# A selective state-space stage: the driving term made by ScalarE scaling and TensorE transposes, scans of 1024 columns, C spread by DMA

## The chip, the cores and the metric

The kernel runs on one core of one Trainium2 chip. The metric is device time in microseconds (us) of one execution, 2279.58 before the change (median of three runs, 2276.42 to 2282.91).

## What is computed

A decoder of two layers over x of 32 sequences x 128 tokens x 128 features, all in float32: causal attention, cross-attention, mixture of experts; then a Mamba block, cross-attention, gated experts; after each one a residual sum and a layer norm. The change is in the Mamba block alone. Its reference, with 256 inner channels d and 16 states n:

```python
xz = einsum('bld,ed->bel', hidden_states, in_proj_w); x, z = split(xz, 2, axis=1)
x = silu(conv1d(x, 4 taps, per channel) + conv_b)
x_dbl = einsum('bdl,kd->bkl', x, x_proj_w)            # 64 rows dt_in, 16 rows Bm, 16 rows Cm
delta = softplus(einsum('brl,dr->bdl', dt_in, dt_proj_w) + dt_proj_b)
A = -exp(A_log)
dA = exp(einsum('bdl,dn->lbdn', delta, A))
dBu = einsum('bdl,bnl,bdl->lbdn', delta, Bm, x)
# over l:  h = dA * h + dBu;   y = einsum('bdn,bn->bd', h, c)
y = (y + x * D) * silu(z);   out = einsum('bdl,od->blo', y, out_proj_w)
```

## The kernel before, in words

Six stages run one after the other. The engines are programmed by hand: each has its own list of instructions, kept in step by counting semaphores (`wait_ge`, `then_inc`). Some counts begin with a credit. `mamba` (from L1495) is the fourth stage. It takes the 32 sequences in 8 groups of 4 (`G`), so a row holds 512 columns (4 sequences x 128 tokens); the partitions hold 128 of the 256 channels, in `TD` = 2 blocks t. `run` issues the front of group 0, then the groups; while group g is scanned, the front of group h = g + 1 and the tail of group g - 1 are laced into the same steps.

The front makes u, z, delta and delta u of a group: on TensorE `entry` (L1597) multiplies weights by the group's columns into one of two ring banks of PSUM, and ScalarE takes each entry out in the order in0, in1, z0, z1, dt, bc, delta0, delta1; VectorE does three convolution taps for each channel block (`tap`, L1780) and, with ScalarE and GpSimd, the softplus (L1803 to L1816). B and C are split into three bf16 parts whose sum is the f32 value (`high`, `mid`, `rest2`), kept in `parts`.

The scan has `U` = 32 units per group: 16 states x 2 channel blocks, each 128x512. For unit m:
- TensorE spreads row n of B over all partitions into a PSUM bank with a matmul by a broadcast one-hot column (`broadcast_b`, L1623), and row n of C likewise once for both blocks (`broadcast_c`, L1630); ScalarE copies the latter to SBUF (`copy_c`, L1743).
- VectorE multiplies that bank by delta u, in place (`drive_unit`, L1823 to L1827).
- ScalarE makes exp(-A delta) with a scale per partition, 127 of 128 columns of each sequence, the first column staying zero, so that one scan runs over four sequences (L1756).
- VectorE scans (`scan_unit`, L1829 to L1834).
- GpSimd multiplies state by C (L1584), and TensorE adds that into a sum bank with a matmul by the identity (`sum_state`, L1635). The sum bank begins with D u (L1666).

After 32 units VectorE multiplies the sum by silu(z) (`gated_output`, L1836), TensorE projects out (`project_out`, L1641), and the normalisation follows (`tail_dve_variance`, L63; `tail_dve_norm`, L79; `tail_pe`, `tail_act`); SP stores the rows (`sp_stage`).

Of the kernel before, what the change touches and what calls it, by code (L numbers as in the profile page):

```python
# [13 lines left out]
F32 = mybir.dt.float32  # L14
# [6 lines left out]
P = 128  # L21
# [1473 lines left out]
def mamba(c, nc, stage):  # L1495
# [3 lines left out]

# [5 lines left out]
    U = NS * TD  # L1512
    R, RD, RR, RC = 4, 8, 8, 4
    BC = 2 * NS
    LOG_EXP = "natural_log_exp_and_others"
    ENTRIES = ["in0", "in1", "z0", "z1", "dt", "bc", "delta0", "delta1"]
    NE = len(ENTRIES)
    padded = sb("m_padded", [P, TD, G, P + KC - 1])
    conv, u = sb("m_conv", [P, TD, W]), sb("m_u", [P, TD, W])
    z, gate = sb("m_z", [P, TD, W]), sb("m_gate", [P, TD, W])  # L1520
    dt_in = sb("m_dt_in", [P, W])
    bc, rest, rest2 = sb("m_bc", [3 * BC, W]), sb("m_rest", [3 * BC, W]), sb("m_rest2", [3 * BC, W])
    high, mid = sb("m_high", [3 * BC, W], BF16), sb("m_mid", [3 * BC, W], BF16)
    parts = sb("m_parts", [P, W], BF16)
    exp_v, one_plus = sb("m_exp_v", [P, TD, W]), sb("m_one_plus", [P, TD, W])
    lost, log_part = exp_v, one_plus
    positive = sb("m_positive", [P, TD, W])
    delta, du = sb("m_delta", [P, TD, W]), sb("m_du", [P, TD, W])
    minus_a, diagonal = sb("m_minus_a", [P, TD, NS]), sb("m_diagonal", [P, TD, P])
    decay, state = sb("m_decay", [P, RD, W]), sb("m_state", [P, R, W])  # L1530
    c_wide = sb("m_c_wide", [P, RC, W])
    read = sb("m_read", [P, RR, W])
    y = sb("m_y", [P, TD, W])

    zeros_set, a_exp, setup_done = sem("m_zeros_set"), sem("m_a_exp"), sem("m_setup_done")
    ring_done, ring_free = sem("m_ring_done"), sem("m_ring_free")
    conv_done, gate_done, u_done = sem("m_conv_done"), sem("m_gate_done"), sem("m_u_done")
    rest_done, mid_done, rest2_done, parts_ready = sem("m_rest_done"), sem("m_mid_done"), sem("m_rest2_done"), sem("m_parts_ready")
    abs_done, exp_v_done, one_plus_done = sem("m_abs_done"), sem("m_exp_v_done"), sem("m_one_plus_done")
    log_done, lost_done, linear_done = sem("m_log_done"), sem("m_lost_done"), sem("m_linear_done")  # L1540
    delta_done = sem("m_delta_done")
    b_done, c_done, c_copied = sem("m_b_done"), sem("m_c_done"), sem("m_c_copied")
    decay_done, drive_done, scanned = sem("m_decay_done"), sem("m_drive_done"), sem("m_scanned")
    read_done, summed, y_ready = sem("m_read_done"), sem("m_summed"), sem("m_y_ready")
    out_done = sem("m_out_done")
    drive_bank, c_bank = [bank(0), bank(1)], bank(2)
    ring_bank, sum_bank = [bank(3), bank(6)], [bank(4), bank(5)]
# [17 lines left out]
    with nc.Block() as block:  # L1565
        @block.sync
        def _(sp):
            sp_stage(c, sp)

        @block.gpsimd  # L1570
        def _(pool):
# [5 lines left out]

            def group(g, h, tail):
                for m in range(U):
                    n = m // TD  # L1580
                    pool.wait_ge(scanned, g * U + (m + 1 + RD))
                    pool.wait_ge(c_copied, g * NS + (n + 2))
                    pool.wait_ge(summed, g * U + (m + 1))
                    pool.tensor_tensor(read[:, m % RR, :], state[:, m % R, :], c_wide[:, n % RC, :], ALU.mult).then_inc(read_done, 1)  # L1584
                    if m == 5 and tail is not None:
                        tail_pool(c, pool, tail + n0)
                    if m == 28 and h is not None:
                        add_linear(h)

            for buffer in (padded, decay, dt_in, parts):  # L1590
                last = pool.memset(buffer[:], 0.0)
# [4 lines left out]
        def _(pe):  # L1596
            def entry(h, name, products):  # L1597

                pe.wait_ge(ring_free, number(h, name) + 1)
                out = ring_bank[ENTRIES.index(name) % 2]  # L1600
                for i, (rows, weights, operand) in enumerate(products):
                    last = pe.matmul(out[0:rows, :], weights, operand, start=(i == 0), stop=(i == len(products) - 1))
                last.then_inc(ring_done, 1)

            def front_step(h, n):
                if n == 0:
# [10 lines left out]
                if n == 9:  # L1617
                    pe.wait_ge(ring_free, number(h, "dt") + 3)
# [470 lines left out]
```

## Time and profile before

| what | us |
|---|---|
| median of 3 runs | 2279.58 (2276.42 to 2282.91) |
| the profiled execution's own time | 2276.59 |
| its span in the profile | 2274.8 |
| the state-space stage, from clearing its buffers to the copy of the last normalised group | 1042.06 to 1716.66 |
| busy over the whole span | TensorE 1756.3, VectorE 1620.8, ScalarE 1142.6, GpSimd 971.4 |

The profile names engines PE (TensorE, matmuls), PEld (its weight loads), DVE (VectorE), ACT (ScalarE), POOL (GpSimd) and SP (SyncE, which issues the DMAs). A row of a timeline gives start and duration in us, engine, line of the kernel, operation, output<-inputs, how many were merged, and in brackets how long the engine had been idle and what released it. A row of the groups gives line, engine, operation, tiles, shapes, count, then busy us and mean ns of one, then idle time of the engine just before them. An f32 matmul stands as two records. A window's row gives the busy time of each engine in a stretch, and the clock granted to TensorE as a share of its full 2.4 GHz. The end of a record is not the pace: records of one engine overlap by some 0.1 us.

### The profile page before, as it was taken

The numbers are of one execution on the slowest core, as the hardware profiler recorded it, in microseconds if no ns is written. First come the engines' busy times: TensorE is split into PE (matmuls) and PEld (weight loads), VectorE is DVE, ScalarE is ACT, GpSimd is POOL, SyncE is SP. The second block draws the span as 40 slices with busy tenths as digits, with TensorE's granted clock in tenths as the row PEclk, the third lists the DMA queues.
The fourth block names the chain that finished last, engine by engine and source line by source line (L and its number), as shares of the span: only waits on it lengthen the run. The fifth ranks groups of instructions, "written<-read, shape, count | busy, mean of one in ns | idle before, by whom it ended". The sixth has DMA issues, their size and how long they took to land. (4 is left out here: it accounts for less than half of the span.)

```text
span 2274.8 us, 35130 instructions
## 1 busy us (share of the span) xinstructions
PE 1756.3 (77%) x11227; PEld 1084.4 (48%) x11330; DVE 1620.8 (71%) x2494; ACT 1142.6 (50%) x1855; POOL 971.4 (43%) x783
## 2 busy tenths in 40 slices
PE   6999999996587766585777877777776988688887
PEld 5777777774355555573222332332324666333332
DVE  3555555554999962664989988898895996555555
ACT  4555555553678763003665565565543765223332
POOL 1222222222366764001656656666564665022233
PEclk9999999998578767796989899898897998799999
DMA  3000000000000000000000000000001100000000
GB/s 121 16 10 9 14 14 14 9 15 11 6 11 8 12 7 14 10 18 9 1 5 0 5 5 0 5 5 5 0 5 45 33 34 15 0 5 9 5 9 9
DMA packets 26086, 30.00 MB, mean 13 GB/s; under 512 B 4807, under 2 KB 17556, under 8 KB 25876
## 3 DMA queue, kind: packets, MB, share of 16 engines
q1 hardware_dynamic: 26004, 28.95, 3.8%
q8 instruction: 47, 0.77, 0.1%
q14 instruction: 35, 0.29, 0.0%
HBM read 14.26 MB, written 2.10 MB: 7 GB/s over the span
## 5 line engine op out<-in xcount | busy, mean ns | idle before, releaser
L1584 POOL TENSOR_TENSOR m_read<-m_state,m_c_wide 128x512 f32<-128x512 f32 x256 | 362.4, 1416 | 240.4 <-DVE m_state L1833 226.0
L1833 DVE TENSOR_TENSOR_SCAN m_state<-m_decay,psum 128x512 f32<-128x512 f32 x256 | 312.2, 1220 | 12.4 <-issue 0.5
L1638 PE MATMUL psum<-m_read,w_ident 128*128 128x512 f32 x512 | 293.1, 661 | 24.6 <-POOL m_read L1584 18.0
L218 POOL TENSOR_TENSOR probs<-probs,row_inv 128x512 f32<-128x512 f32 x128 | 130.3, 1039 | 386.5 <-DVE row_inv L426 386.5
L415 DVE TENSOR_REDUCE row_max<-psum 128x4 f32<-128x512 f32 x128 | 87.8, 686 | 200.3 <-PE psum L264 200.1
L770 PE MATMUL psum<-w_ident,s_probs 128*77 128x128 f32 x1024 | 173.9, 315 | 42.7 <-POOL s_probs L652 31.3
L1826 DVE TENSOR_TENSOR psum<-psum,m_du 128x512 f32<-128x512 f32 x256 | 175.1, 684 | 42.0 <-PE psum L1627 40.2
L652 POOL TENSOR_TENSOR s_probs<-s_probs,s_row_inv 128x1232 f32<-128x1232 f32 x64 | 143.8, 2247 | 116.1 <-DVE s_row_inv L996 115.9
L1627 PE MATMUL psum<-m_parts,part_rows 128*128 128x512 bf16 x247 | 104.4, 428 | 100.1 <-DVE m_state L1833 99.1
L893 ACT ACTIVATE s_probsT<-psum 77x512 f32<-77x512 f32 x256 | 143.6, 588 | 75.3 <-PE psum L770 74.3
L770 PEld LDWEIGHTS psum<-w_ident,s_probs 128*77 128x77 f32 x1024 | 132.3, 169 | 95.6 <-issue 38.9
L1756 ACT ACTIVATE m_decay<-m_delta,m_minus_a 128x508 f32<-128x508 f32 x256 | 169.4, 714 | 4.3 <-DVE m_delta L1816 4.0
L359 ACT ACTIVATE probs<-probs 128x512 f32<-128x512 f32 x128 | 80.7, 631 | 155.3 <-DVE probs L417 155.3
L1746 ACT ACTIVATE m_c_wide<-psum 128x512 f32<-128x512 f32 x128 | 76.6, 598 | 153.1 <-PE psum L1632 150.0
L1638 PEld LDWEIGHTS psum<-m_read,w_ident 128*128 128x128 f32 x512 | 107.2, 214 | 95.1 <-POOL m_read L1584 50.3
L1627 PEld LDWEIGHTS psum<-m_parts,part_rows 128*128 128x128 bf16 x256 | 26.3, 103 | 253.7 <-DVE m_state L1833 219.6
L98 POOL TENSOR_TENSOR rstd<-var_eps,w_minus_half 128x4 f32<-128x4 f32 x48 | 48.6, 1012 | 207.0 <-DVE var_eps L76 168.0
L1438 DVE SCALAR_TENSOR_TENSOR f_scaled<-psum,xT_all 128x512 f32<-128x512 f32 x64 | 44.2, 691 | 108.2 <-PE psum L1144 85.6
L1340 POOL TENSOR_TENSOR f_expert_sum<-f_expert_sum,f_product 128x512 f32<-128x512 f32 x56 | 71.0, 1268 | 103.1 <-DVE f_product L1464 103.1
L1421 ACT ACTIVATE f_hidden<-psum,w_f_b 128x512 f32<-128x512 f32 x64 | 44.0, 687 | 137.4 <-PE psum L1369 106.4
L961 DVE TENSOR_REDUCE s_row_max<-psum 128x16 f32<-128x1232 f32 x64 | 91.4, 1428 | 27.5 <-PE psum L726 27.4
L115 ACT ACTIVATE xT_all<-psum 128x512 f32 (+1 forms) x40 | 23.8, 596 | 148.1 <-PE psum L107 147.6
(248 smaller groups left out, 4167.1 us busy)
## 6 DMA issues: line engine op xcount, KB each, us to landing
x_all<-ys SPq DMA_DIRECT2D x40, 256.0 KB, 2.3
ctxTs<-in_ctxT SPq DMA_DIRECT2D x16, 154.0 KB, 2.2
xTs<-in_xT SPq DMA_DIRECT2D x8, 256.0 KB, 2.7
xs<-in_x SPq DMA_DIRECT2D x8, 256.0 KB, 2.7
s_xT<-xT_all SPq DMA_DIRECT2D x8, 256.0 KB, 3.4
out<-ys SPq DMA_DIRECT2D x8, 256.0 KB, 2.3
w_f_w<-in_f_w SPq DMA_DIRECT2D x3, 512.0 KB
s_mask_int<-in_mask SPq DMA_DIRECT2D x1, 1232.0 KB, 6.0
```

The source lines that it names most:

```text
L218: pool.tensor_tensor(probs[:, q % 4, :, :], probs[:, q % 4, :, :], row_inv[:, q % 4, :].unsqueeze(2).broadcast_to([P, 4, P]), ALU.mult).th ...
L415: dve.tensor_reduce(row_max[:, half, :], src, X, ALU.max)
L652: pool.tensor_tensor(probs[:, j, :, :], probs[:, j, :, :], inverse, ALU.mult).then_inc(normed, 1)
L770: last = pe.transpose(out[0:SC, m * P:(m + 1) * P], probs[:, (j - TURN) % G, k * HC + m, :], c.w["ident"][:, :])
L893: act.activation(probsT[0:SC, (j - TURN) % 2, k * HC:(k + 1) * HC, :], src, ACT.Copy).then_inc(ring_free, 1)
L961: dve.tensor_reduce(largest, score_banks, X, ALU.max)
L1584: pool.tensor_tensor(read[:, m % RR, :], state[:, m % R, :], c_wide[:, n % RC, :], ALU.mult).then_inc(read_done, 1)
L1627: pe.matmul(drive_bank[m % 2][:, :], c.part_rows[:, n:n + 1].broadcast_to([P, P]), parts[:, :], start=True, stop=True).then_inc(b_done, 1)
L1638: pe.matmul(sum_bank[t][:, :], c.w["ident"][:, :], read[:, m % RR, :], start=False, stop=(n == NS - 1)).then_inc(summed, 1)
L1756: act.activation(by_sequence(decay[:, m % RD, :])[:, :, 1:], by_sequence(delta[:, t, :])[:, :, 1:], ACT.Exp, scale=minus_a[:, t, n:n + 1]) ...
L1826: dve.tensor_tensor(drive_bank[m % 2][:, :], drive_bank[m % 2][:, :], du[:, m % TD, :], ALU.mult).then_inc(drive_done, 1)
L1833: dve.tensor_tensor_scan(state[:, m % R, :], decay[:, m % RD, :], drive_bank[m % 2][:, :], 0.0, ALU.mult, ALU.add).then_inc(scanned, 1)
```

## The change

A unit is now a pair: 8 states x one sequence x one channel block, 1024 columns, and a group has 16 units (block of states and pair of sequences, `k // 4`; sequence in the pair, `k // 2 % 2`; channel block, `k % 2`). One scan runs over the 8 states of one sequence.
- Delta u is turned by TensorE (tokens on the partitions), copied to SBUF by ScalarE (`duT`), and scaled there by B of one state as a scale per partition (`products`: 64 activations of 128x256 per group); TensorE turns each product back into two PSUM banks (`drive`: 8 transposes per unit). The matmuls that spread B and C, VectorE's multiplication, the copies of C and the three-part split go.
- C goes to DRAM once per group and comes back in four loads spread over all partitions.
- GpSimd multiplies in place in the ring of states; the sum is made by 8 matmuls of 128 columns per unit.
- Decays are made per state for two sequences (64 activations of 128x254 per group), a block of 16 ahead.
- The front is in0, dbc (dt, B and C in one), delta0, delta1, z0, z1 through one ring bank; in1, B turned and delta u turned share the output bank. gate and u now use one activation table between two loads.

The diff, cut to its core:

```diff
-    U = NS * TD
-    R, RD, RR, RC = 4, 8, 8, 4
+    U = 4 * G
+    NB = NS // 2
+    R = 4
+    ENTRIES = ["in0", "dbc", "delta0", "delta1", "z0", "z1"]
...
+    duT = sb("m_duT", [P, G, TD, P])
+    product = sb("m_product", [P, 2, NB, TD, P])
+    decay, state = sb("m_decay", [P, 2, TD, 2, NB, P]), sb("m_state", [P, R, NB, P])
+    c_wide = sb("m_c_wide", [P, 4, NB, 2 * P])
+    DECAY_CREDIT, SCAN_CREDIT, DRIVE_CREDIT = 1, 5, 1
+    DECAYS = TD * NB
...
+            def load_c(g, block, former):
+                if block == 0:
+                    sp.wait_ge(c_stored, (g + 2) * 16)
+                    sp.sem_inc(c_seen, 1)
+                if former:
+                    sp.wait_ge(read_done, g * U + (4 * block + 4 - U + R))
+                sp.dma_start(c_wide[:, block, :, :],
+                             c_dram[states(block), block // 2 * 2 * P:(block // 2 + 1) * 2 * P].partition_broadcast(P))\
+                    .then_inc(c_loaded[block], 16)
...
+            def read_unit(g, k):
+                block, j, t = parts_of(k)
+                pool.wait_ge(scanned, g * U + (k + 1 + SCAN_CREDIT))
+                if k % 4 == 0:
+                    pool.wait_ge(c_loaded[block], (g + 1) * 16)
+                pool.tensor_tensor(state[:, k % R, :, :], state[:, k % R, :, :], c_wide[:, block, :, j * P:(j + 1) * P],
+                                   ALU.mult).then_inc(read_done, 1)
...
+            def front_step(h, k, former):
+                if k == 0:
+                    entry(h, "in0", [(P, c.w["m_in"][:, 0:P], columns_of(c, h))])
+                    if former:
+                        pe.wait_ge(duT_copied, h * 2)
+                    pe.matmul(late_bank[:, :], c.w["m_in"][:, P:2 * P], columns_of(c, h), start=True, stop=True)\
+                        .then_inc(in1_done, 1)
+                if k == 4:
+                    pe.wait_ge(u_done, h * TD + TD)
+                    entry(h, "dbc", [(DR + 2 * NS, c.w["m_x_proj"][:, t, :], u[:, t, :]) for t in range(TD)])
                 for t in range(TD):
+                    if k == 5 + t:
+                        pe.wait_ge(ring_free, number(h, "dbc") + 2)
+                        entry(h, f"delta{t}", [(P, c.w["m_dt"][0:DR, t * P:(t + 1) * P], dbc[0:DR, :])])
+                    if k == 8 + t:
                         entry(h, f"z{t}", [(P, c.w["m_in"][:, (TD + t) * P:(TD + t + 1) * P], columns_of(c, h))])
...
+                if k == 11:
+                    turn_du(h, 0, former)
+                if k == 14:
+                    turn_du(h, 1, former)
...
+            def drive(g, k):
+                t = k % 2
+                pe.wait_ge(scanned, g * U + (k - 1 + SCAN_CREDIT))
+                pe.wait_ge(product_done, g * (U // 2) + (k // 2 + 1))
+                for n in range(NB):
+                    last = pe.transpose(drive_banks(k)[:, n // 4, n % 4 * P:(n % 4 + 1) * P],
+                                        product[:, k // 2 % 2, n, t, :], c.w["ident"][:, :])
+                last.then_inc(drive_done, 1)
...
+            def sum_state(g, k):
+                pe.wait_ge(read_done, g * U + (k + 1 + R))
+                for n in range(NB):
+                    last = pe.matmul(sums(k), c.w["ident"][:, :], state[:, k % R, n, :],
+                                     start=False, stop=(k % 8 == 7 and n == NB - 1))
+                last.then_inc(summed, 1)
...
+                for k in range(U):
+                    if k + 1 < U:
+                        drive(g, k + 1)
+                    elif h is not None:
+                        drive(h, 0)
+                    if k >= 2:
+                        sum_state(g, k - 2)
+                    elif tail is not None:
+                        sum_state(tail, U - 2 + k)
+                    if k in (0, 2):
+                        skip(g, k // 2)
+                    if h is not None:
+                        front_step(h, k, True)
+                    if k == 3 and tail is not None:
+                        project_out(tail, h is not None)
+                    if k == 7 and tail is not None:
                         tail_pe(c, pe, tail + n0, c.y_bank)
...
+            def decays(g, block, which):
+                act.wait_ge(delta_done, g + 1)
+                act.wait_ge(scanned, g * U + (4 * block - 4 + SCAN_CREDIT))
+                for i in which:
+                    t, n = i // NB, i % NB
+                    at = states(block).start + n
+                    act.activation(decay[:, block % 2, t, :, n, 1:], by_sequence(delta[:, t, :])[:, pair(block), 1:],
+                                   ACT.Exp, scale=minus_a[:, t, at:at + 1]).then_inc(decay_done, 1)
+            def products(g, q, which, former):
+                block, j = q // 2, 2 * (q // 4) + q % 2
+                if former:
+                    act.wait_ge(drive_done, g * U + (2 * q - 2 + DRIVE_CREDIT))
+                act.wait_ge(duT_copied, g * 2 + (block // 2 + 1))
+                for n in which:
+                    at = states(block).start + n
+                    last = act.activation(product[:, q % 2, n, :, :], duT[:, j, :, :], ACT.Copy, scale=bT[:, j, at:at + 1])
+                if n == NB - 1:
+                    last.then_inc(product_done, 1)
...
+                    which = (range(6), range(6, 11), range(11, 16), ())[k % 4]
+                    if k < 12 and which:
+                        decays(g, k // 4 + 1, which)
+                    if k < 14:
+                        products(g, k // 2 + 1, range(4 * (k % 2), 4 * (k % 2) + 4), k >= 2 or tail is not None)
+                    if k == 3:
+                        act.wait_ge(y_ready, g * 2 + 2)
                         act.activation(gate[:, :, :], z[:, :, :], ACT.Silu).then_inc(gate_done, 1)
                         if h is None:
                             act.preload_act_table_set(LOG_EXP)
+                    if k == 8 and tail is not None:
+                        tail_act(c, act, tail + n0, c.y_bank)
                     if h is not None:
+                        front_step(h, k, True)
+                    if k == 13 and h is not None:
+                        take_b(h, True)
+                    if k >= 14 and h is not None:
+                        products(h, 0, range(4 * (k % 2), 4 * (k % 2) + 4), True)
+                    if k >= 12 and which and h is not None:
+                        decays(h, 0, which)
...
+            def scan_unit(g, k):
+                block, j, t = parts_of(k)
+                dve.wait_ge(decay_done, g * (4 * DECAYS) + (block * DECAYS + (t + 1) * NB + DECAY_CREDIT))
+                dve.wait_ge(drive_done, g * U + (k + 1 + DRIVE_CREDIT))
+                dve.wait_ge(summed, g * U + (k + 1))
+                dve.tensor_tensor_scan(state[:, k % R, :, :].rearrange("p n t -> p (n t)"),
+                                       decay[:, block % 2, t, j, :, :].rearrange("p n t -> p (n t)"),
+                                       drive_banks(k).rearrange("p q t -> p (q t)"), 0.0,
                                        ALU.mult, ALU.add).then_inc(scanned, 1)
...
+            def gated_output(g, p):
+                dve.wait_ge(summed, g * U + (8 * p + 8 + R))
+                if p == 0:
+                    dve.wait_ge(gate_done, g + 1)
+                    dve.wait_ge(out_done, g + 1)
...
+                for k in range(U):
+                    if k == 11 and h is not None:
                         make_delta(h)
+                        make_du(h)
+                    scan_unit(g, k)
+                    if tail is not None:
+                        tail_step(tail, k)
                     if h is not None:
+                        front_step(h, k, True)
+                    if k == 12:
+                        gated_output(g, 0)
```

In VectorE's `tail_step` the second half of the gated output is at k = 1, variance at k = 4, normalisation at k = 6; in its `front_step` the taps are at k = 1 (two) and k = 2, the softplus at k = 8. ScalarE's `front_step` takes in0 and in1 at k = 0, makes u at k = 3 behind `conv_done`, and takes dbc at 4, delta0 and delta1 at 5 and 6, z0 and z1 at 8 and 9, turned B at 10, turned delta u at 12 and 15.

## Rows read from the trace of the kernel before

**Rows 1.** Windows: us, busy us (instructions) of each engine, PEclk, DMA share, GB/s.
```profile
1234.50:1313.00 78.50, 59.71 (x149) 23.61 (x151) 72.48 (x91) 47.60 (x75) 48.84 (x34) 0.88 0.01 3
...
1077.60:1636.40 558.80, 416.27 (x1051) 162.66 (x1069) 506.70 (x628) 335.61 (x524) 343.57 (x237) 0.92 0.01 3
```
**Rows 2.** Groups of instructions by line and shape, 1234 to 1312.5 us, one group of sequences.
```profile
L1833 DVE TENSOR_TENSOR_SCAN m_state<-m_decay,psum 128x512 f32<-128x512 f32 x32 | 39.0, 1220 | 1.1
...
L1826 DVE TENSOR_TENSOR psum<-psum,m_du 128x512 f32<-128x512 f32 x32 | 21.9, 686 | 4.8 <-PE psum L1627 4.7
L1756 ACT ACTIVATE m_decay<-m_delta,m_minus_a 128x508 f32<-128x508 f32 x32 | 21.2, 715 | 0.0
...
L1746 ACT ACTIVATE m_c_wide<-psum 128x512 f32<-128x512 f32 x16 | 9.6, 599 | 17.1 <-PE psum L1632 16.8 <-remote 0.3
...
L1788 DVE SCALAR_TENSOR_TENSOR m_conv<-m_padded,w_m_conv,m_conv 128x512 f32<-128x512 f32 x6 | 4.4, 726 | 0.0
...
L1842 DVE TENSOR_TENSOR m_y<-psum,m_gate 128x512 f32<-128x512 f32 x2 | 1.3, 672 | 0.0
```
**Rows 3.** Timeline of VectorE: the first scans of groups 0 and 7, and the last.
```profile
1077.58 1.22 DVE L1833 TENSOR_TENSOR_SCAN m_state<-m_decay,psum 128x512 f32<-128x512 f32 x1
...
1636.42 1.22 DVE L1833 TENSOR_TENSOR_SCAN m_state<-m_decay,psum 128x512 f32<-128x512 f32 x1
...
1703.64 1.22 DVE L1833 TENSOR_TENSOR_SCAN m_state<-m_decay,psum 128x512 f32<-128x512 f32 x1
```
**Rows 4.** Groups by shape over the whole span: one of VectorE, one of GpSimd.
```profile
L1124 DVE TENSOR_SCALAR e_r_chosen<-e_r_rank 128x256 f32<-128x256 f32 x1 | 0.3, 294 | 0.1
...
L1575 POOL TENSOR_TENSOR m_positive<-m_positive,m_exp_v 128x1024 f32<-128x1024 f32 x8 | 18.8, 2345 | 24.3 <-DVE m_exp_v L1809 24.3
```
**Rows 5.** ScalarE: a pair of decays in the timeline; groups by shape, whole span.
```profile
1236.65 1.31 ACT L1756 ACTIVATE m_decay<-m_delta,m_minus_a 128x508 f32<-128x508 f32 x2
...
L1708 ACT ACT_TABLE_LOAD x8 | 10.3, 1283 | 0.1
...
L1708 ACT ACTIVATE m_u<-m_conv 128x512 f32<-128x512 f32 x16 | 10.1, 631 | 16.2 <-DVE m_conv L1788 16.2
...
L1763 ACT ACTIVATE m_gate<-m_z 128x1024 f32<-128x1024 f32 x8 | 8.5, 1058 | 0.1
...
L1736 ACT ACTIVATE m_parts<-m_mid 32x512 bf16<-32x512 bf16 x8 | 5.0, 629 | 0.1
```
**Rows 6.** Timeline of TensorE, 1390 to 1475 us: bursts at full clock.
```profile
1394.67 1.88 PE L1602 MATMUL psum<-xT_all,w_m_in 128*128 x4
...
1400.09 1.95 PE L1648 MATMUL psum<-w_m_out,m_y 128*128 128x128 f32 x16
...
1428.60 0.60 PE L107 MATMUL psum<-w_ident,ys 128*128 128x128 f32 x4
```
**Rows 7.** DMA issues: output<-input, count, KB each, median us to landing.
```profile
s_mask_int<-in_mask SPq DMA_DIRECT2D x1, 1232.0 KB, 6.0
```
**Rows 8.** TensorE after an idle stretch (timeline); windows there and in the cross-attention stage.
```profile
1459.84 0.61 PE L1632 MATMUL psum<-m_parts,part_rows 128*128 128x512 bf16 x1 [4.49 <-ACT m_c_wide L1746]
...
1460.66 1.92 PE L1638 MATMUL psum<-m_read,w_ident 128*128 128x512 f32 x2
...
1466.27 1.02 PE L1638 MATMUL psum<-m_read,w_ident 128*128 128x512 f32 x2
...
1459.84:1466.05 6.21, 6.21 (x10) 2.60 (x11) 4.91 (x7) 1.15 (x2) 4.24 (x3) 0.55 0.00 0
...
560.00:900.00 340.00, 239.96 (x2091) 171.15 (x2092) 277.48 (x343) 231.74 (x341) 202.94 (x165) 0.73 0.03 10
```
**Rows 9.** Timeline before the first scan: clearing a buffer, and the first delta.
```profile
1042.96 3.51 POOL L1591 MEMSET m_decay<- 128x4096 f32 x1
...
1074.23 1.23 DVE L1816 TENSOR_TENSOR m_delta<-m_positive,m_one_plus 128x1024 f32<-128x1024 f32 x1 [2.46 <-POOL m_positive L1575]
```

More of the change, by code:

```diff
@@ L1576, in add_linear @@
                     .then_inc(linear_done, 1)
-            def group(g, h, tail):
[L1579 to L1585, printed above, removed]
+            def read_unit(g, k):
[5 more added lines that the diff above has]
+                                   ALU.mult).then_inc(read_done, 1)
+            def group(g, h, tail):
+                for k in range(U):
+                    read_unit(g, k)
+                    if k == 4 and tail is not None:
                         tail_pool(c, pool, tail + n0)
-                    if m == 28 and h is not None:
+                    if k == 9 and h is not None:
                         add_linear(h)
-            for buffer in (padded, decay, dt_in, parts):
+            for buffer in (padded, decay):
                 last = pool.memset(buffer[:], 0.0)
@@ L1641, in project_out @@
-            def project_out(g):
-                pe.wait_ge(y_ready, g * TD + 4)
+                if k == 10:
+                    if former:
+                        pe.wait_ge(c.yT_copied, h + n0)
+                    for j in range(G):
+                        last = pe.matmul(late_bank[:, j * NS:(j + 1) * NS], dbc[BROW:BROW + NS, j * P:(j + 1) * P],
+                                         c.w["ident"][BROW:BROW + NS, BROW:BROW + NS], start=True, stop=True)
+                    last.then_inc(bT_turned, 1)
@@ L1718, in front_step @@
[L1718 to L1719 removed]
+                if k == 4:
+                    src = taken(h, "dbc")
+                    act.wait_ge(c_stored, (h + 1) * 16)
+                    if former:
+                        act.wait_ge(c_loaded[3], h * 16)
+                    act.activation(dbc[:, :], src[0:DR + 2 * NS, :], ACT.Copy).then_inc(ring_free, 1)
+                for t in range(TD):
+                    if k == 5 + t:
                         src = taken(h, f"delta{t}")
@@ new lines, in take_b @@
+            def take_b(h, former):
+                act.wait_ge(bT_copied, h + 1)
+                if former:
+                    act.wait_ge(product_done, h * (U // 2))
+                act.activation(bT[:, :, :], bT_next[:, :, :], ACT.Copy).then_inc(bT_taken, 1)
+                act.wait_ge(bT_taken, h + 1)
+            def front(h):
+                for k in range(U):
+                    front_step(h, k, False)
+                take_b(h, False)
+                decays(h, 0, range(DECAYS))
+                products(h, 0, range(NB), False)
```

346 lines of the change are left out of this document (152 added, 194 removed).

## The prediction, made before the changed kernel was run

> **What bounds the kernel now.** I read the windows of the state-space stage first: from its first scan to the first scan of the last group, 558.8 us, VectorE is busy for 506.7 and no other engine for more than 416; ScalarE has 335.6, GpSimd 343.6 [rows 1]. Then the groups of instructions of one group of sequences: its 32 scans take 39.0 us of VectorE and the 32 multiplications of B by delta u, done in place in PSUM, another 21.9; with taps and the layer norm VectorE is filled, and its idle time is small (4.8 us, most before the multiplication) [rows 2]. Last the timeline, for the pace: first scans at 1077.58 and, seven groups later, 1636.42, so (1636.42 - 1077.58) / 7 = 79.8 us a group; the last group, without a next front beside it, takes 67.2 to its last scan at 1703.64 [rows 3]. VectorE is the bound, and ScalarE has slack.
>
> The sum is made against the profiled execution, 2276.59 us (span 2274.8, and 1.8 around it); it lies 3.0 below the median shown. Over 0.3%, some 7 us, counts as a change.
>
> **The change, part by part.**
>
> *VectorE.* The 32 multiplications go. 32 scans of 512 become 16 of 1024. No row has a scan of 1024: doubled whole it costs 2.44 us; with the fixed part counted once (no more than the 0.294 us of a whole VectorE operation of 256 columns [rows 4]) at least 2.15. I take 2.3, in the middle. So 16 x 2.3 = 37 us, and with what was there besides (72.5 busy [rows 1] - 39.0 - 21.9 = 11.6, up to 15 as successive records overlap) about 50 us of a group. VectorE stops being the bound.
>
> *ScalarE.* Decays: 64 of 254 elements in place of 32 of 508. A pair of 508 ends 1.31 us after it starts, each lasting 0.715, so one follows the other at 0.60 [rows 2, 5]. An element costs (1058 - 631) / 512 = 0.834 ns [rows 5], so 254 fewer leave 0.60 - 0.21 = 0.39. Products (new): 64 copies of 128x256 with a scale per partition. Not in the trace: below, a copy without such a scale, 0.599 [rows 2] - 0.21 for 256 columns fewer - 0.11 overlap = 0.28; above, a decay's 0.715 - 0.21 with no overlap, 0.50. I take 0.40, by the decay, which has the same operands and memories. Together 64 x 0.39 + 64 x 0.40 = 51 us. The rest: 47.6 busy [rows 1] - 32 x 0.60 - 16 x 0.49 for copies of C, which go, = 20.6; off go two of four table loads at 1.28, since gate and u now share one, and six copies of the split at 0.5 to 0.63 [rows 5], on come two copies of turned delta u at 0.5 and two of B: 15. ScalarE's work is 66 us a group, and it runs in order.
>
> The Trainium skill, "ScalarE: Activation LUTs", section "Rules for kernel authors", says to do a multiplication on VectorE and not on ScalarE, which speaks against this change. The trace agrees as far as it goes: a 128x256 operation with a constant took VectorE 0.294 us [rows 4], and there the products would be 64 x 0.29 = 19 us on an engine with some 30 us free.
>
> *TensorE.* At full clock four transposes take 0.60 and 16 records of 128 columns 1.95; four records of 512 take 1.88 [rows 6]. So per unit: drive, 8 transposes, 0.9; sum, 8 products by the identity in two records each, 1.8; 16 units 43 us. In0, in1, dt with B and C, delta and z are 0.86 per weight block: 7; skip terms 2.2, output 1.9, turns of delta u and B 1.3: 56 us. Less than ScalarE's 66, but in series with it, below.
>
> *GpSimd.* 16 multiplications of 1024, in place. The one of that size takes 2.35 [rows 4]: 38, plus 2.35 and 1.0 as before: 41 us, hidden behind ScalarE; without that cover a unit's read would end 2.4 us after its scan, where the sum runs two units later.
>
> *SP and DMA.* Per group one store of C (32 KB) and four loads of 1 MB spread over the partitions. The nearest row, 1232 KB so spread, landed in 6.0 us [rows 7]; rows of 1 KB may make it twice that. Block 3 is asked for as a group starts and used at its unit 12; the others once the block before is read, a dozen units ahead. A unit is over 4 us, so even 12 us is hidden. On SP's queue the store of the former group's rows stands behind the store of C; nothing in this stage waits for the one but the next normalisation, a group later.
>
> *Waits between ScalarE and TensorE: what is late next.* TensorE's step k issues drive(k+1), sum(k-2), then its front entry. For odd k, drive(k+1) waits for the products that ScalarE finishes in its own step k; and ScalarE, directly behind these products, takes the front entry of the same step. So it stands while TensorE does drive 0.9, sum 1.8, entry 0.9 and two hand-overs: 4.0 us (a hand-over is put at 0.2, an estimate: the burst of four transposes outlasts four of the sixteen records' pace by 0.60 - 4 x 0.12 = 0.1 [rows 6], and a signal comes on top), at k = 5 (delta0) and k = 9 (z1). Walked in the same way, from the last products on:
> - k=0 (in0): TensorE needs two drives, two sums, skip, in0, 7.7 us; ScalarE has 6 decays and 4 products, 4.0: waits 3.7.
> - k=3 (u): the former group's unit 15 is summed in TensorE's step 1, after step 1's products; VectorE stands at the gated output for it, then does y 0.7, two taps of both blocks 2.6, a scan 2.3, the third tap 1.3 [rows 2]: 9.7 after those products, ScalarE needs 7.4: 2.3 to 2.7.
> - k=4 (dt, B, C): behind drive(4), sum, output, drive(5), sum: 1.9. k=8 (z0): 1.8. k=12 (turned delta u): 2.0. k=15: 0.7.
>
> Sum of waits 20.5; a group takes 66 + 20.5 = 86.5 us at full clock.
>
> *TensorE's clock.* Each of these waits mirrors an idle TensorE: from its even step's end to the next products it has nothing, some 4 us before k = 1, 5, 7, 9, 11 and 13. After 4.49 us idle the trace shows matmuls of 512 at twice their time (1.92 for two against 1.02) for the next 6.2 us, at a granted clock of 0.55, nearly all at 1.2 GHz [rows 8]. A resumed stretch (drive, sum, entry) is 3.6 us at 2.4 GHz; at half clock up to 7.2, so up to 3.2 more in each of six, and nothing where the clock holds. The cross-attention stage, with many transposes and a TensorE that waits often, had 0.73 over 340 us [rows 8]; I take 2.4 each: 14.5. A group: 101 us, with ends at 86.5 and 106.
>
> *Ends of the stage.* Before the first scan: the delta at 1074.23 led to a scan 3.35 later. Now come delta u 1.2, two turns with copies 2.4, B 0.4, 16 decays 6.3, 8 products 3.2, drive 1.9: 15.4. Clearing twice the decay buffer adds 3.5 [rows 9], dropping two small buffers takes 1.2, merging dt with B and C about 1.5. Net +13. The first group has no former one to finish: 6 us shorter, 95. The last group has no front: ScalarE 48 x 0.39 + 56 x 0.40 + 4 = 45, drain of units 14 and 15 6.4, waits 3.6: 55 against 67.2, -12. The read and sum of the last unit are 2 longer.
>
> **Sum.** 13 + (95 - 79.8) + 6 x (101 - 79.8) - 12 + 2 = +145. 2276.6 + 145 = 2422 us.
>
> **The rivals.**
> A, the clock holds at 2.4 GHz (sums of f32 between the transposes keep it up): 86.5 a group, 80.5 the first: 13 + 0.7 + 40.2 - 13 + 2 = +43, 2320. For it: the stage now has 0.92 [rows 1]; against: idle stretches that long already cost clock, and these are six a group.
> B, the clock stays low for most of the stage: then even steps double too, TensorE's 56 become over 100, and eight pairs of steps at 14.4 us make 115 a group: 13 + 29 + 211 - 6 + 2 = +249, 2526. For it: the 0.73.
> C, faster: ScalarE's queue alone sets the pace, because the waits on front entries fall beside its work. The place is the odd steps; were entries ready when the products end, a group would be 66 and some 3 of block edges, 69 (first 67): 13 - 13 - 65 - 14 + 2 = -77, 2200. It decides once the waits together are under 13.8 us (79.8 - 66). Against: at k = 5 and 9 alone they are 8 by order of issue. Products at 0.28 would take 7.7 off and leave a group still near 79, so that by itself is no change.
>
> **How the numbers follow.** My forecast 0.51, A 0.22, B 0.10, C 0.13; 0.04 is for a balance near zero, half of it within 0.3%. Slower 0.51 + 0.22 + 0.10 + 0.02 = 0.85, no change 0.02, faster 0.13. The range 2300 to 2500 holds the forecast and A, with the ends of the products' price (64 x 0.1 us, some 50 us either way over eight groups, half of it met by the waits) and of the clock (86.5 to 106 a group); B and C are left out.
>
> **What would show it.** After: ScalarE's products near 0.5 us each, one per 0.40, its busy time about 66 a group, and idle time of ScalarE before delta, z, in0 and dbc, released by TensorE, of 20 us a group or more; VectorE idle, waiting for TensorE's drive; TensorE at a granted clock near 0.7 to 0.8. A group from first scan to first scan of about 101. I am wrong if ScalarE is over 90% busy in the stage, if its products start under 0.3 us apart, or if TensorE never idles 3 us.

## The result, and the profile after

The changed kernel takes 2425.60 us (median of four runs, 2420.16 to 2428.19) against 2281.24 for the kernel before beside it: a ratio of 1.0632, 95% interval 1.0606 to 1.0659. It is slower by 6%, 3.6 us above the forecast and inside its range. Its profiled execution took 2426.64 us, 150.05 more than the one of before.

First the windows of the kernel after (span us, busy us and instructions of each engine, PEclk, DMA share, GB/s): seven groups from first scan to first scan, one group, and the stretch from the start of the stage to its first scan.

```profile
1103.00:1787.60 684.60, 492.12 (x3043) 442.70 (x3055) 380.39 (x280) 465.02 (x1057) 291.07 (x125) 0.84 0.14 44
1292.23:1391.13 98.90, 71.38 (x446) 64.29 (x448) 55.21 (x43) 66.51 (x152) 41.73 (x18) 0.85 0.14 46
1049.30:1103.00 53.70, 20.32 (x42) 9.02 (x43) 15.21 (x14) 27.37 (x53) 10.17 (x3) 0.53 0.24 79
```

Against [rows 1] VectorE has fallen from 91% busy to 56%, and no engine has taken its place: the busiest, TensorE, is at 72% in the group, ScalarE at 67%. A group takes 98.9 us, and nothing in it is full. Such a stage is bound by what waits on what. The first scans of groups 0 and 7 and the last scan, from VectorE's timeline, answer to [rows 3]:

```profile
1102.97 2.29 DVE L1943 TENSOR_TENSOR_SCAN m_state<-m_decay,psum 128x1024 f32<-128x1024 f32 x1 [15.67 <-PE psum L1711]
...
1787.57 2.29 DVE L1943 TENSOR_TENSOR_SCAN m_state<-m_decay,psum 128x1024 f32<-128x1024 f32 x1 [4.04 <-PE psum L1711]
...
1845.14 2.29 DVE L1943 TENSOR_TENSOR_SCAN m_state<-m_decay,psum 128x1024 f32<-128x1024 f32 x1 [0.38 <-PE psum L1711]
```

The groups of instructions of that one group (busy us, mean ns, idle time before and its releaser) answer to [rows 2]:

```profile
L1943 DVE TENSOR_TENSOR_SCAN m_state<-m_decay,psum 128x1024 f32<-128x1024 f32 x17 | 38.7, 2283 | 28.7 <-PE psum L1711 24.4 <-ACT m_decay L1839 3.8 <-issue 0.5
L1635 POOL TENSOR_TENSOR m_state<-m_state,m_c_wide 128x1024 f32<-128x1024 f32 x16 | 38.4, 2403 | 57.1 <-DVE m_state L1943 57.1
L1839 ACT ACTIVATE m_decay<-m_delta,m_minus_a 128x254 f32<-128x254 f32 x65 | 27.1, 498 | 0.0
L1850 ACT ACTIVATE m_product<-m_duT,m_bT 128x256 f32<-128x256 f32 x64 | 26.9, 498 | 0.0
...
L1711 PE MATMUL psum<-w_ident,m_product 128*128 128x128 f32 x128 | 21.1, 319 | 27.4 <-ACT m_product L1850 25.2 <-DVE m_state L1943 2.2
...
L1907 DVE SCALAR_TENSOR_TENSOR m_conv<-m_padded,w_m_conv,m_conv 128x512 f32<-128x512 f32 x6 | 6.3, 1093 | 0.1
```

VectorE's scan waits 24.4 us for TensorE's drive (L1711), and the drive waits 25.2 us for ScalarE's products (L1850). What ScalarE waits for in the same group is in its list of waits (total us, times, longest):

```profile
ACT m_z L1817 <- PE psum L1657: 8.3, 2, 5.5
ACT m_u L1796 <- DVE m_conv L1907: 7.5, 1, 7.5
ACT m_conv L1808 <- PE psum L1657: 5.5, 1, 5.5
ACT m_conv L1782 <- PE psum L1657: 5.2, 1, 5.2
ACT m_duT L1828 <- PE psum L1673: 4.6, 1, 4.6
ACT m_dbc L1803 <- PE psum L1657: 0.9, 1, 0.9
```

It waits for TensorE's front entries (L1657, L1673) and for u, 32.0 us in all: 66.5 busy + 32.0 = 98.5 of the 98.9. Busy and idle time of any engine add up to the group, so this sum alone proves nothing; that these waits set the pace is shown by e1 below. The two engines wait for each other in turn. TensorE's timeline around one such exchange shows the clock:

```profile
1332.38 1.97 PE L1711 MATMUL psum<-w_ident,m_product 128*128 128x128 f32 x8 [4.42 <-ACT m_product L1850]
1334.14 2.55 PE L1726 MATMUL psum<-m_state,w_ident 128*128 128x128 f32 x16
1336.62 1.12 PE L1657 MATMUL psum<-m_dbc,w_m_dt 64*128 64x512 f32 x2
1337.67 1.10 PE L1711 MATMUL psum<-w_ident,m_product 128*128 128x128 f32 x8
1338.61 1.95 PE L1726 MATMUL psum<-m_state,w_ident 128*128 128x128 f32 x16
```

After 4.42 us idle eight transposes take 1.97 us; 5 us later the same eight take 1.10. And the entry (L1657), for which ScalarE stands, comes behind drive and sum.

Where the 150 us went: the start of the stage took 18.1 longer (53.7 from the table load to the first scan, 35.5 before); the first group 90.6 against the mean of 79.8 before, +10.8 (the first group of before itself took 77.6); groups 1 to 6 took 99.0 on average, against the same mean 6 x 19.2 = +115; the last 57.6 against 67.2, -9.6; the end, from the last scan on, +3.7. That is 138. The other 12 lie outside the stage, in code that the change leaves alone, 7 ahead of it and 5 behind: the window from 900 to 1042 us has a granted clock of 0.78 here and 0.81 before. Among the profiled runs below that window shows 0.77 to 0.81, and the stage begins anywhere from 1036.3 us (e3) to 1051.6 (e4), so a total carries up to 15 us that no edit made; the groups are the safer comparison. The medians differ by 144.

### The profile page after: what moved, and what is told of

Read it like the earlier page. It is cut to its first block and busy times, and to the rows that moved or that the text cites. A ratio compares the mean times of both kernels' runs of the same rounds, so it can differ in the third digit from the quotient of the medians.

```text
span 2424.7 us, 39071 instructions
## 1 busy us (share of the span) xinstructions
PE 1855.5 (77%) x13555; PEld 1414.5 (58%) x13650; DVE 1475.8 (61%) x2094; ACT 1292.4 (53%) x2465; POOL 918.0 (38%) x653
## 5 line engine op out<-in xcount | busy, mean ns | idle before, releaser
L1635 POOL TENSOR_TENSOR m_state<-m_state,m_c_wide 128x1024 f32<-128x1024 f32 x128 | 306.5, 2399 | 435.2 <-DVE m_state L1943 435.2
L1943 DVE TENSOR_TENSOR_SCAN m_state<-m_decay,psum 128x1024 f32<-128x1024 f32 x128 | 291.0, 2282 | 211.9 <-PE psum L1711 186.9
L1711 PE MATMUL psum<-w_ident,m_product 128*128 128x128 f32 x1024 | 171.3, 323 | 209.7 <-ACT m_product L1850 195.2
L1726 PE MATMUL psum<-m_state,w_ident 128*128 128x128 f32 x2048 | 313.3, 319 | 0.0
L1726 PEld LDWEIGHTS psum<-m_state,w_ident 128*128 128x128 f32 x2048 | 304.3, 235 | 0.0
L1711 PEld LDWEIGHTS psum<-w_ident,m_product 128*128 128x128 f32 x1024 | 142.8, 167 | 249.2 <-ACT m_product L1850 174.5
L1850 ACT ACTIVATE m_product<-m_duT,m_bT 128x256 f32<-128x256 f32 x512 | 215.1, 498 | 1.5 <-PE psum L1711 1.5
L1839 ACT ACTIVATE m_decay<-m_delta,m_minus_a 128x254 f32<-128x254 f32 x512 | 213.0, 497 | 5.0 <-DVE m_state L1943 4.6
L86 DVE TENSOR_SCALAR ys<-resid,meanvar,rstd 128x128 f32<-128x128 f32 x192 | 94.5, 554 | 10.2 <-POOL rstd L98 10.2
```

Source lines behind the costliest of these rows:

```text
L86: last = dve.tensor_scalar(c.ys[:, j, :], c.resid[:, j, :], c.meanvar[:, j, 0:1], c.rstd[:, j:j + 1], ALU.subtract, ALU.mult)
L1635: pool.tensor_tensor(state[:, k % R, :, :], state[:, k % R, :, :], c_wide[:, block, :, j * P:(j + 1) * P], ALU.mult).then_inc(read_done, 1)
L1711: last = pe.transpose(drive_banks(k)[:, n // 4, n % 4 * P:(n % 4 + 1) * P], product[:, k // 2 % 2, n, t, :], c.w["ident"][:, :])
L1726: last = pe.matmul(sums(k), c.w["ident"][:, :], state[:, k % R, n, :], start=False, stop=(k % 8 == 7 and n == NB - 1))
L1839: act.activation(decay[:, block % 2, t, :, n, 1:], by_sequence(delta[:, t, :])[:, pair(block), 1:], ACT.Exp, scale=minus_a[:, t, at:at + 1 ...
L1850: last = act.activation(product[:, q % 2, n, :, :], duT[:, j, :, :], ACT.Copy, scale=bT[:, j, at:at + 1])
```

## The experiments

Each is an edit of the changed kernel, shown cut to its core (`...` marks a cut); the numbers of lines move by a few. "Group" is the mean of groups 1 to 6, first scan to first scan. e7 and e8 leave out seven eighths of the product by C.

| run | us, median | ratio to before (95%) | group us |
|---|---|---|---|
| the change | 2425.60 | 1.0632 (1.0606 to 1.0659) | 99.0 |
| e1, entry first | 2265.07 | 0.9937 (0.9915 to 0.9959) | 75.1 |
| e2, TensorE kept busy | 2355.21 | 1.0325 (1.0301 to 1.0348) | 88.8 |
| e4, C loaded twice | 2419.64 | 1.0606 (1.0576 to 1.0636) | 99.0 |
| e5, taps first | 2400.41 | 1.0526 (1.0500 to 1.0551) | 95.6 |
| e15, entry first and taps first | 2224.52 | 0.9747 (0.9725 to 0.9768) | 69.8 |
| e3, products on VectorE | 2423.89 | 1.0642 (1.0608 to 1.0676) | 98.0 |
| e6, e15 and half the products on VectorE | 2358.95 | 1.0345 (1.0321 to 1.0369) | 88.2 |
| e135, e15 and all products on VectorE | 2431.02 | 1.0658 (1.0634 to 1.0682) | 98.3 |
| e7, e3 with short GpSimd work | 2235.83 | 0.9798 (0.9777 to 0.9820) | 73.5 |
| e8, the change with short GpSimd work | 2418.89 | 1.0610 (1.0587 to 1.0633) | 99.0 |
| e9, e15 and z on VectorE | 2224.27 | 0.9754 (0.9722 to 0.9785) | 70.6 |

**e1: the order of issue.**

```diff
                 for k in range(U):
+                    if h is not None:
+                        front_step(h, k, True)
                     if k + 1 < U:
                         drive(g, k + 1)
...
-                    if h is not None:
-                        front_step(h, k, True)
```

> Edit of the changed kernel: TensorE's step issues the next front's entry ahead of the drive and the sum of that step, not behind them. Nothing else is touched. Theory (ScalarE's 66 us of work and TensorE stand in series by order of issue): ScalarE's waits for in0, dt-B-C, delta, z and the turned delta u go from some 25 us of a group to under 5, the wait for u (7.5) stays; a group goes from 99 to 74-80, the time to 2250-2295. Rival 1 (it is TensorE's clock: idle stretches and slow bursts behind them): the bursts stay slow, a group stays at 88 or more, the time over 2345. Rival 2 (ScalarE's queue is simply too long, order does not matter): no change, over 2410.

2265.07 us: two moved lines give back 160 us, and the kernel is 0.6% faster than the one before. One group's window and all of ScalarE's waits in it:

```profile
1243.90:1318.77 74.87, 62.80 (x448) 55.83 (x448) 57.34 (x42) 66.02 (x152) 41.81 (x19) 0.93 0.21 60
```
```profile
ACT m_u L1796 <- DVE m_conv L1907: 5.0, 1, 5.0
ACT m_duT L1828 <- PE psum L1673: 1.9, 1, 1.9
ACT m_conv L1808 <- PE psum L1657: 0.9, 1, 0.9
ACT m_decay L1839 <- DVE m_state L1943: 0.9, 1, 0.9
```

ScalarE's work is what it was, 66.0; its waits fell from 32.0 to 8.7, and 66.0 + 8.7 is 74.7 of the group's 74.9. The wait for u, expected to stay at 7.5, fell to 5.0 as well. Rival 1, the clock alone, had over 2345, rival 2 over 2410: both fall. TensorE's clock rose with it, from 0.85 to 0.93, without an edit aimed at it: its longest idle stretch in the group is 2.83 us, where the change has five of 3.26 to 5.21. So part of the 23.9 us that a group gained came back through the clock; how much, no run separates.

**e2: the clock alone.** The order is left alone, and TensorE is given work in the six idle stretches that the prediction names (`busy` holds their steps).

```diff
-            def drive(g, k):
+            def drive(g, k, busy=()):
...
+                if k - 1 in busy:
+                    for _ in range(10):
+                        pe.matmul(sum_bank[(k - 3) // 8 % 2][:, :], c.ident16[:, :], c.zeros16[:, :], start=False, stop=False)
                 pe.wait_ge(product_done, g * (U // 2) + (k // 2 + 1))
```

> Edit of the changed kernel: in steps 1, 5, 7, 9, 11 and 13, before TensorE waits for the products of the next drive, it adds ten products of bf16 zeros by the identity, 512 columns each, to the sum that is open (the result is the same). Prediction's own terms: the clock lost behind the six idle stretches is 14.5 us of a group, so with the clock held a group goes from 99 to 84-90 and the time to 2320-2365. Rival 1 (everything above ScalarE's work is clock): a group under 80, under 2290. Rival 3 (the clock costs nothing on the path, order of issue and VectorE do): 2405-2440.

2355.21. One group:

```profile
1277.07:1366.54 89.47, 73.59 (x507) 58.88 (x507) 55.09 (x43) 67.33 (x154) 41.77 (x18) 0.97 0.17 52
```

The granted clock goes from 0.85 to 0.97, the group from 99.0 to 88.8. So holding the clock gives back 10.2 us of a group, and the waits that are left, 21.9 (in0 3.6, u 6.5, dbc 0.7, delta 4.0, z 5.3, turned delta u 1.8; in four of the six groups in0 takes 5.1 or 5.2 and u 5.0), come from order and from VectorE.

**e4: the loads of C.**

```diff
+                for i in range(2):
+                    if i:
+                        sp.wait_ge(c_loaded[block], g * 32 + 16)
-                sp.dma_start(c_wide[:, block, :, :],
+                    sp.dma_start(c_wide[:, block, :, :],
...
```

> Edit of the changed kernel: each of the four loads of C (1 MB spread over the partitions) of a group is made twice, the second after the first has landed. Theory (the loads are hidden and load nothing that the path needs): 2419-2433, a group at 99. Rival 4 (the spread of C by DMA holds back the scans' engines, by a late landing or by the memory): each doubled load costs what it cost, 1 to 6 us of a group, over 2435.

2419.64, and groups of 98.7 to 99.5 as with single loads. 64 loads of 1024 KB at a median of 6.1 us to landing in place of 32 at 6.0 move nothing: the loads of C are hidden.

**e5: the wait for u.** VectorE's timeline of the change, ahead of the u that ScalarE waits 7.5 us for, shows the gated output (L1954) held up for TensorE's last sum, and the taps (L1907) behind it:

```profile
1311.15 0.69 DVE L1954 TENSOR_TENSOR m_positive<-psum,m_gate 128x512 f32<-128x512 f32 x1 [12.88 <-PE psum L1726]
1311.76 2.90 DVE L1907 SCALAR_TENSOR_TENSOR m_conv<-m_padded,w_m_conv,m_conv 128x512 f32<-128x512 f32 x4
1314.88 2.29 DVE L1943 TENSOR_TENSOR_SCAN m_state<-m_decay,psum 128x1024 f32<-128x1024 f32 x1 [0.23 <-issue]
1317.08 3.49 DVE L1907 SCALAR_TENSOR_TENSOR m_conv<-m_padded,w_m_conv,m_conv 128x512 f32<-128x512 f32 x2
```

The gated output itself is late because TensorE does drive and sum ahead of it at a lowered clock, behind 5.21 us idle; at full clock they take 1.04 and 1.95:

```profile
1305.73 1.97 PE L1711 MATMUL psum<-w_ident,m_product 128*128 128x128 f32 x8 [5.21 <-ACT m_product L1850]
1307.49 3.62 PE L1726 MATMUL psum<-m_state,w_ident 128*128 128x128 f32 x16
```

The edit:

```diff
                 if k == 1:
                     tap(h, 1)
                     tap(h, 2)
-                if k == 2:
                     tap(h, 3)
...
-                    if tail is not None:
-                        tail_step(tail, k)
                     if h is not None:
                         front_step(h, k, True)
+                    if tail is not None:
+                        tail_step(tail, k)
```

> Edit of the changed kernel: VectorE does all three taps of the next group's convolution in step 1 and ahead of the former group's gated output (before: two taps behind the gated output, the third a scan later). Theory: the wait of ScalarE for u, 7.5 us of a group, comes from VectorE standing at the gated output for TensorE's last sum; it goes to 0-3, a group to 92-95, the time to 2380-2400. Rival 5 (the taps are late because GpSimd slows VectorE, two taps 3.5 in place of 1.3 us): the wait stays over 5, the time over 2412.

2400.41, just above the 2380 to 2400 that was expected, and a group of 95.6 above the 92 to 95. In the group looked at, the wait for u goes from 7.5 to 1.9, but the group falls by 3.4 only: the wait for dbc grows from 0.9 to 2.4 and the two for z from 8.3 to 9.0. One wait of a chain passes part of itself to the next.

**e15: both.** The edits of e1 and e5 together.

> Edit of the changed kernel: the entry ahead of drive and sum in TensorE's step, and the three taps ahead of the gated output on VectorE, together. Theory: in the run with the entry first a group was 74.9, ScalarE busy for 66.0 of it and waiting 5.0 for u; with that wait gone a group is 69.5-72, the time 2220-2245. Rival (u is late beside GpSimd, or the gated output, now later, holds TensorE's output and the next sums): a group stays at 74 or more, over 2255.

2224.52 us, 2.5% faster than the kernel before. One group, and ScalarE's waits:

```profile
1239.79:1309.02 69.23, 58.12 (x448) 50.97 (x448) 56.92 (x43) 66.05 (x152) 42.59 (x19) 1.00 0.21 65
```
```profile
ACT m_duT L1828 <- PE psum L1673: 1.7, 1, 1.7
ACT m_decay L1839 <- DVE m_state L1942: 1.2, 2, 0.9
```

The same ScalarE work, 66.05 us, now fills 95% of this group, and its clock is at the full level. Together the two edits win 29.2 us a group, where alone they won 23.9 and 3.4: with the entries in time, u is what ScalarE stands for, and nothing behind it takes the wait over.

**e3, e6, e135: the products on VectorE.** All 64 of a group (e3 in the order of the change, e135 in that of e15), or two of each four (e6), ahead of the scan of their step. The line that changes, of those that move with it:

```diff
...
-                    last = act.activation(product[:, q % 2, n, :, :], duT[:, j, :, :], ACT.Copy, scale=bT[:, j, at:at + 1])
+                    last = dve.tensor_scalar(product[:, q % 2, n, :, :], duT[:, j, :, :], bT[:, j, at:at + 1], None, ALU.mult)
```

> Edit of the changed kernel: the 64 products of a group are made by VectorE, ahead of the scan of their step, in place of ScalarE; TensorE's order is left as the change has it. Prediction's price: 64 x 0.29 = 19 us more on VectorE (55 to 74), 26 less on ScalarE (66 to 40). Theory: ScalarE leaves the path, the drives no longer stand behind entries, VectorE bounds with 74 and a few us of waits: a group of 76-84, 2265-2320. Rival 6 (products with a scale per partition cost VectorE 0.45 or more, or GpSimd slows them so far): VectorE 84 or more, a group over 88, over 2345. Rival 2 (some other queue than ScalarE's sets the 99): no change, over 2405.

> Edit of the changed kernel: entry first and taps first as before, and of each four products two stay on ScalarE and two go to VectorE ahead of its scan. ScalarE 66 - 32 x 0.40 = 53, VectorE 57 + 32 x 0.29 = 66, TensorE 63 in the run with the entry first. Theory: with none of the three over 67 a group is 67-71, a few us under the run with both edits alone: 2200-2235. Rival (three engines at 53 to 66 in one chain by unit wait on each other more, or VectorE is slowed beside GpSimd): no gain over the run with both edits alone, or slower than it.

> Edit of the changed kernel: entry first, taps first, and all 64 products on VectorE. Theory: VectorE, with 57 + 19 = 76 of work, bounds alone: a group of 77-82, 2270-2310, slower than both edits without it (69.5-72). Rival (the page's rule: a product belongs on VectorE, ScalarE is the bound whatever the order): faster than both edits without it.

Three misses of the theory: 2423.89, 2358.95, 2431.02. In e3 ScalarE's work fell to 41.5 us a group, yet the group stayed at 98, with VectorE busy for 96.4 of it. Two groups of instructions in e3, 1290 to 1488 us:

```profile
L1933 DVE TENSOR_SCALAR m_product<-m_duT,m_bT 128x256 f32<-128x256 f32 x131 | 86.3, 718 | 0.8 <-issue 0.3
...
L1635 POOL TENSOR_TENSOR m_state<-m_state,m_c_wide 128x1024 f32<-128x1024 f32 x32 | 77.8, 2430 | 111.1 <-DVE m_state L1942 111.1
```

and that line of VectorE over the whole span (ns: least, median, most):

```profile
L1933 DVE TENSOR_SCALAR m_product<-m_duT,m_bT x512: 316/341/2466, 1079.6 to 1839.8; 128x256 f32<-128x256 f32 x171
```

A product takes 0.34 us in the median and 0.72 on average, because some take up to 2.47, as long as one multiplication of GpSimd (2.43). Ahead of each scan VectorE's products start just as GpSimd starts on the unit whose scan has ended. Four products of e3 with GpSimd idle (its multiplication had ended at 1297.5), and four that meet it:

```profile
1298.20 1.14 DVE L1933 TENSOR_SCALAR m_product<-m_duT,m_bT 128x256 f32<-128x256 f32 x4 [0.16 <-issue]
...
1351.68 3.23 DVE L1933 TENSOR_SCALAR m_product<-m_duT,m_bT 128x256 f32<-128x256 f32 x4
1351.85 2.40 POOL L1635 TENSOR_TENSOR m_state<-m_state,m_c_wide 128x1024 f32<-128x1024 f32 x1 [5.34 <-DVE m_state L1942]
```

In e6 the mean was 1.08: half the products, and as many delays.

**e7, e8: GpSimd's part.** e3 and the change, with GpSimd multiplying 128 of the 1024 columns:

```diff
-                pool.tensor_tensor(state[:, k % R, :, :], state[:, k % R, :, :], c_wide[:, block, :, j * P:(j + 1) * P],
+                pool.tensor_tensor(state[:, k % R, 0:1, :], state[:, k % R, 0:1, :], c_wide[:, block, 0:1, j * P:(j + 1) * P],
```

> Edit of the run with all 64 products on VectorE: GpSimd multiplies by C only 128 of the 1024 columns of each unit (the output leaves seven eighths of that product out). There VectorE's product took 0.34 us in the middle but 0.72 in the mean, up to 2.47, and GpSimd's multiplication 2.43. Theory 7 (a product that starts while GpSimd multiplies stands until it is through): the mean falls to 0.33-0.40, VectorE loses some 24 us of products and 7 of taps, softplus and norm, a group goes from 98 to 70-80, the time to 2230-2300. Rival (the products are held by their own operands, buffers or queue): the mean stays over 0.6, the time over 2390.

> Edit of the changed kernel: the same short multiplication by C on GpSimd (the output leaves seven eighths of that product out), nothing else. If the wait for u came out at 7.5 and not at the predicted 2.5 because the taps stood behind GpSimd (two taps 3.5 in place of 1.3), it falls to 3-5, and a group goes from 99 to 95-97, the time to 2390-2412. Rival (GpSimd is hidden throughout): 2419-2433, the wait over 7.

e7: 2235.83, 188 us less than e3. The same line of VectorE, 1290 to 1488 us:

```profile
L1933 DVE TENSOR_SCALAR m_product<-m_duT,m_bT 128x256 f32<-128x256 f32 x171 | 57.7, 397 | 0.9 <-issue 0.5
```

0.40 in place of 0.72, with nothing of VectorE edited: it stood behind GpSimd. The Trainium skill, "SBUF — State Buffer", section "Who interferes with whom", states that VectorE and GpSimd share a pair of SBUF ports, which an operation that uses the pair holds to its end while the other's waits; the longest product, as long as GpSimd's multiplication, agrees.

e8: 2418.89, no gain, against what I expected. The wait for u fell from 7.5 to 5.6 with taps of at most 0.95 us, but that for dbc, next in ScalarE's queue, rose from 0.9 to 2.8, and the group stayed at 99.0:

```profile
ACT m_u L1796 <- DVE m_conv L1907: 5.6, 1, 5.6
...
ACT m_dbc L1803 <- PE psum L1657: 2.8, 1, 2.8
```

In the order that the change has, what VectorE loses beside GpSimd is off the path.

**e9: what bounds e15.** On top of e15 the two copies of z go to VectorE, and GpSimd clears one column of each decay run in place of all:

```diff
...
-                        act.activation(z[:, t, :], taken(h, f"z{t}")[:, :], ACT.Copy).then_inc(ring_free, 1)
+                        dve.tensor_copy(z[:, t, :], ring_bank[:, :]).then_inc(ring_free, 1)
...
-            for buffer in (padded, decay):
-                last = pool.memset(buffer[:], 0.0)
+            pool.memset(padded[:], 0.0)
+            for i in range(2):
+                for t in range(TD):
+                    last = pool.memset(decay[:, i, t, :, :, 0:1], 0.0)
```

> Edit of the run with entry first and taps first (2224.5, a group 69.3 of which ScalarE is busy 66): the two copies of z out of PSUM go from ScalarE to VectorE, and GpSimd clears only the first column of each decay run at the start, not all 8192 columns. Theory (that run is bound by ScalarE's queue alone): each group falls by what ScalarE loses, 2 x 0.49 = 1.0, to 68.0-68.7, and the start by 4-6: 2207-2216. Rival (TensorE or VectorE sets 69.3 by now, or z copied by VectorE behind a scan holds up the next entry): a group stays at 69.3 or more, only the start is won: 2217 or more.

2224.27, the time of e15 (its four runs span 2215 to 2227). ScalarE's work fell by 1.0 to 65.1, but the group rose from 69.8 to 70.6. In the group looked at, ScalarE's wait for the turned delta u grew:

```profile
ACT m_duT L1827 <- PE psum L1675: 3.0, 1, 3.0
ACT m_decay L1838 <- DVE m_state L1948: 1.2, 2, 0.9
```

VectorE makes delta and delta u in order behind the copies, and the turn waits for it. So e15 is not bound by ScalarE's queue alone; which loop of the three engines sets its 69.8 is open.

The second edit did win time, which the longer groups used up: the stage came to its first scan 48.8 us after it began, where e15 took 55.1. The first VectorE operation of the stage in the change, and in e9, where GpSimd clears the columns in four short operations:

```profile
1050.86 6.31 DVE L1990 TENSOR_SCALAR m_minus_a<-m_minus_a 128x32 f32<-128x32 f32 x1 [4.27 <-ACT m_minus_a L1892]
1046.78 0.18 DVE L1995 TENSOR_SCALAR m_minus_a<-m_minus_a 128x32 f32<-128x32 f32 x1 [4.27 <-ACT m_minus_a L1892]
```

## Why the prediction was right, point by point

The mechanism was right, and so, to 2 us, was the size of a group; that the total came within 4 us is luck. Inside the stage the forecast was +145 against 138 measured (the start 5 more, the groups 16 less, the last group and the end 4 more), and 12 us outside the stage, which it had at nothing, made up for it. Inside a group, too, terms that were too small (u) and too large (clock) cancel:

- **ScalarE's work**, 66 us: 66.5. The products start 0.40 us apart (four last 1.69, eight 3.29), as taken by the nearness to the decays.
- **Waits by order of issue**, 20.5 at full clock: 21.9 in e2, where the clock was 0.97. Without u that is 15.4 to 16.9, against 18 walked: delta 4.0 as walked, in0 3.6 to 5.2 (3.7), z 5.3 (5.8), the turned delta u 1.8 (2.7), dbc 0.7 (1.9). The walk through both engines' lists was the step that carried the forecast, and e1 shows the cause: same work, another order, 24 us a group less.
- **Clock**, 14.5: 10.2 by e2, over-sized by 4.3. Of the six idle stretches of some 4 us five came out at 3.26 to 5.21 and the last at 2.00, and the granted clock of the stage was 0.84, above the 0.7 to 0.8 named as a sign. A group of 101 came out at 99.0, the first at 90.6 in place of 95.
- **u**, 2.3 to 2.7: 7.5, mis-sized. The gated output began 5.5 us after step 1's products in place of 2.8, for TensorE's drive and sum ahead of it ran at the lowered clock. Behind it the first four records of taps took 2.90 us, the 0.726 each of [rows 2], but the last two, beside GpSimd, 3.49. By e8 GpSimd's share of that is 1.9 us and costs nothing; by e5 the whole wait costs 3.4.
- **Start**, +13: +18.1. From delta to the first scan 18.2 us passed, not 15.4: ScalarE stood 3.28 and 1.27 us for the two turns of delta u, and the clock of the stretch was 0.53. Delta itself came 35.5 us after the table load, not 32.2: 3.3 more where the prediction had 0.8: the first entry began 8.3 us after the load, not 5.7, u was there 3.8 later than before, and of the 1.5 that merging dt with B and C was to save only 0.5 is seen. Clearing the buffers, 0.97 and 6.92 us on GpSimd, held VectorE's 128x32 multiplication for 6.31, as e9 shows with 0.18. Last group 57.6 (55); end +3.7 (+2).
- **Scan** 2.28 (2.3), **GpSimd** 2.40 (2.35) and hidden (e8), **C** landing in 6.0 us and hidden (e4): as taken.
- **VectorE's price for the products**, 64 x 0.29 = 19 us with some 30 free: wrong. By [rows 4] alone it left out who else runs; beside GpSimd they cost 64 x 0.72 = 46 us, and VectorE fills the group (e3). The rule of the Trainium skill, "ScalarE: Activation LUTs", section "Rules for kernel authors", to multiply on VectorE, does not hold in this stage as long as GpSimd multiplies by C in step with the scans; in e15's order ScalarE, at 0.40, was the better place by 28 us a group (69.8 against e135's 98.3).

The rivals: A (2320, clock held) is what e2 came near to, 88.8 a group for its 86.5. C (69 a group, 2200) was right in its condition: it decides once the waits are under 13.8 us. In the groups shown e1 has 8.7 and passes the kernel before, e15 has 2.9 at 69.2. B (115 a group) needed the clock low for most of the stage; it was 0.84.

## What to carry to other kernels

Where two engines with queues in order feed each other twice in a step, write down both queues step by step and ask which item the other engine is standing for: here ScalarE stood for an entry that TensorE issued behind a drive and a sum, and moving it ahead of them was worth more than the change cost. A stage in which no engine is over three quarters busy, as here, is where to look for such a chain; a list of waits names the suspects, and only an edit of the order shows which of them set the pace. Before work is moved to an idle engine, look at what runs beside it: VectorE's share of free time was no use while GpSimd worked in the same stretch.

## What the runs showed of the hardware

A VectorE multiplication of 128x256 by a scale per partition took 0.34 us in the median and up to 2.47 beside a GpSimd multiplication of 2.43. Not only operations with two inputs from SBUF are held (taps of the change 0.73 at least, 0.75 in the median, 2.85 at most), but this one with a single input too, and scans, which take one operand from PSUM, are not: 2.26 to 2.29 throughout the change. TensorE's granted clock in the stage went from 0.84 to 0.98 (e15, groups 1 to 6) by reordering alone.
